# Two VectorE passes moved to GpSimd, and two reciprocal steps merged into one, in a three-layer attention and expert kernel

### What does this kernel compute?

```python
x = x + xattn0(_layernorm(x), ctx)           # 16 heads, softmax over 128 keys
x = x + ffn0(_layernorm(x))                  # shared experts + top 2 of 16 routed experts
x = x + xattn1(_layernorm(x), ctx)
x = x + block(_layernorm(x))                 # block as below

def block(x):                                # "L1_ffn"
    h = _ln(x, ln1_g, ln1_b)
    scores = jnp.einsum('bhqd,bhkd->bhqk', q, k) / hd ** 0.5
    attn = jax.nn.softmax(jnp.where(causal, scores, -jnp.inf), axis=-1)
    a = o @ Wo + bo + x
    h2 = _ln(a, ln2_g, ln2_b)
    ...
    return moe + a                           # top 2 of 8 experts
```

### Which lines change?

Three edits. The reciprocal over the 16 sums and the pass that repeats it 16 times become one reciprocal that reads the sums repeated and writes 256 columns; the reciprocal's old place, between the maxima of groups 0 and 1, is empty. Layer 1's second norm leaves VectorE, where it was one pass, and becomes two passes on GpSimd, each behind a small "stand" instruction, between the output bias and the spreading of the keys. The copy of xfT to xT_all in layer 0 moves to GpSimd for tiles 0 to 11 and stays on VectorE for the last four.

```diff
--- before.py
+++ after.py
@@ -141,7 +141,6 @@
         Pr = [sb(f"Pr{i}", [P, HG, P]) for i in range(2)]
         PT = [sb(f"PT{i}", [P, HG, P]) for i in range(2)]
         sums = [sb(f"sums{i}", [P, H]) for i in range(2)]
-        inv = [sb(f"inv{i}", [P, H]) for i in range(2)]
         rec = [sb(f"rec{i}", [P, D]) for i in range(2)]
         rbc = [sb(f"rbc{i}", [P, D]) for i in range(2)]
         On = [sb(f"On{i}", [P, DC, P]) for i in range(2)]
@@ -239,7 +238,6 @@
         s_T = sem("s_T")
         s_PT = sem("s_PT")
         s_PV = sem("s_PV")
-        s_inv = sem("s_inv")
         s_rec = sem("s_rec")
         s_R = sem("s_R")
         s_Re = sem("s_Re")
@@ -251,6 +249,7 @@
         s_ve2 = sem("s_ve2")
         s_rs2 = sem("s_rs2")
         s_xl = sem("s_xl")
+        s_cen = sem("s_cen")
         s_fT = sem("s_fT")
         s_fTe = sem("s_fTe")
         s_again = sem("s_again")
@@ -570,6 +569,17 @@
                 pool.tensor_tensor(rstd[p][:, :], var_eps[p][:, :], neg_half[:, :], ALU.pow).then_inc(s_rs, 1)
 
 
+            def normalise2(b, p):
+                t = NB + b
+                pool.wait_ge(s_rs2, t + 1)
+                wait(pool, s_xl, t)
+                stand(12)
+                pool.tensor_tensor(XL[:, b, :], X[:, b, :], mv2[p][:, 0:1].broadcast_to([P, D]), ALU.subtract).then_inc(s_cen, 1)
+                pool.wait_ge(s_cen, b + 1)
+                stand(13)
+                pool.tensor_tensor(XL[:, b, :], XL[:, b, :], rstd2[p][:, :].broadcast_to([P, D]), ALU.mult).then_inc(s_xl, 1)
+
+
             def rstd2_of(t, p):
                 pool.wait_ge(s_mv2, t + 1)
                 pool.tensor_tensor(var_eps2[p][:, :], mv2[p][:, 1:2], eps[:, :], ALU.add).then_inc(s_ve2, 1)
@@ -585,6 +595,10 @@
                                        Kt[p][:, c, :].unsqueeze(1).broadcast_to([P, 2, P]),
                                        pairmask[:, :].unsqueeze(2).broadcast_to([P, 2, P]),
                                        ALU.mult).then_inc(s_Kbd, 1)
+
+            def keep_turned(b, p):
+                pool.wait_ge(s_fTe, b + 1)
+                pool.tensor_copy(xT_all[:, :, bass.ds(b * P, P)], xfT[p][:, :, :]).then_inc(s_xall, 1)
 
             def add_out_bias(layer, b):
                 x = stream[layer]
@@ -624,6 +638,10 @@
 
                     pool.wait_ge(s_xn, t0 + b + 1)
                     add_out_bias(layer, b)
+                    if layer == 0 and neighbour(layer, b, -4) == layer:
+                        keep_turned(b - 4, p)
+                    if ended == 1:
+                        normalise2(at(b, -3), q)
                     if neighbour(layer, b, 1) is not None:
                         spread_keys(t0 + b + 1, q)
                     if ended == 2:
@@ -986,15 +1004,11 @@
                 wait(dve, s_PV, 2 * t + g // 2)
                 dve.tensor_copy(PT[g % 2][:, :, :].rearrange("p h k -> p (h k)"), ps_S[g][:, :]).then_inc(s_PT, 1)
 
-            def reciprocals(t, p):
+            def repeat_reciprocals(t, p):
                 dve.wait_ge(s_exp, NG * t + NG)
-                dve.reciprocal(inv[p][:, :], sums[p][:, :]).then_inc(s_inv, 1)
-
-            def repeat_reciprocals(t, p):
-                dve.wait_ge(s_inv, t + 1)
                 wait(dve, s_R, t - 1)
-                dve.tensor_scalar(rec[p][:, :].rearrange("p (h w) -> p h w", h=H),
-                                  inv[p][:, :].unsqueeze(2).broadcast_to([P, H, DH]), 1.0, None, ALU.mult).then_inc(s_rec, 1)
+                dve.reciprocal(rec[p][:, :].rearrange("p (h w) -> p h w", h=H),
+                               sums[p][:, :].unsqueeze(2).broadcast_to([P, H, DH])).then_inc(s_rec, 1)
 
             def heads_out(t, p):
                 dve.wait_ge(s_PV, 2 * t + 2)
@@ -1027,19 +1041,19 @@
 
 
             def normalise2(layer, b, p):
+                if layer == 1:
+                    return
                 t = NB * layer + b
                 dve.wait_ge(s_rs2, t + 1)
-                if layer != 1:
-                    f = NB * (layer // 2) + b
-                    wait(dve, s_fT, f - 1)
-                    wait(dve, s_kept, f - 1)
-                y = XL[:, b, :] if layer == 1 else xf[p][:, :]
-                dve.tensor_scalar(y, stream[layer][:, b, :], mv2[p][:, 0:1], rstd2[p][:, :],
+                f = NB * (layer // 2) + b
+                wait(dve, s_fT, f - 1)
+                wait(dve, s_kept, f - 1)
+                dve.tensor_scalar(xf[p][:, :], stream[layer][:, b, :], mv2[p][:, 0:1], rstd2[p][:, :],
                                   ALU.subtract, ALU.mult).then_inc(s_xl, 1)
 
             def logits_out(phase, b, p, ps=ps_F):
                 f = NB * phase + b
-                if phase == 0:
+                if phase == 0 and isinstance(b, int) and b >= NB - 4:
                     dve.wait_ge(s_fTe, f + 1)
                     dve.tensor_scalar(xT_all[:, :, bass.ds(b * P, P)], xfT[p][:, :, :], 1.0, None, ALU.mult).then_inc(s_xall, 1)
                 dve.wait_ge(s_lg, f + 1)
@@ -1245,7 +1259,6 @@
                     route(2 if places else 1)
                     maxima(t, 0)
                     if before is not None:
-                        reciprocals(t - 1, q)
                         if before2 is not None:
                             dve.wait_ge(s_res, t - 1)
                         probs_out(t - 1, 3)
@@ -1324,7 +1337,6 @@
                     dve.bn_aggr(mv2[p][:, :], stats2[p][:, :]).then_inc(s_mv2, 1)
 
                 route(1)
-                reciprocals(t, 1)
                 repeat_reciprocals(t, 1)
                 probs_out(t, 2)
                 residual(x, t - 1, NB - 2)
```

### Where does the old version spend its time?

How to read it: one execution, slowest core, us unless ns; L and a number is a source line. 1 busy time by engine, 2 the same in 40 slices (tenths; PEclk the granted TensorE clock), 3 DMA queues, 4 the chain that set the end, 5 groups by cost and what they waited for, 6 DMA issues and landing times.

```text
span 1068.1 us, 22936 instructions
## 1 busy us (share of the span) xinstructions
PE 926.1 (87%) x6714; PEld 735.8 (69%) x6715; DVE 559.7 (52%) x1412; ACT 568.7 (53%) x2252; POOL 416.5 (39%) x747
## 2 busy tenths in 40 slices
PE   5899998796888499999999999973469999999993
PEld 4678877564666377777777777752358888888882
DVE  2688888663333379999887878967001000101010
ACT  3678877410222177767787888861234443543442
POOL 4342325550322355646334433385243223233222
PEclk9999999798999699999999999995689999999997
DMA  7421231134656211111002200023474224344324
GB/s 213 140 90 51 74 109 45 53 128 141 185 166 190 83 46 36 41 33 41 2 2 90 100 11 14 12 88 123 102 207 114 40 32 111 59 115 98 66 40 108
DMA packets 69938, 90.78 MB, mean 85 GB/s; under 512 B 11556, under 2 KB 60780, under 8 KB 69804
## 3 DMA queue, kind: packets, MB, share of 16 engines
q0 software_dynamic: 17776, 42.63, 15.6%
q1 hardware_dynamic: 52092, 47.29, 14.4%
HBM read 53.23 MB, written 38.76 MB: 86 GB/s over the span
## 4 chain that ended last, share of the span: by engine, by line
PE 62%; DVE 8%; DMA 7%; issue 6%; SPq 5%; ACT 5%; POOL 5%; POOLq 0%; ACTq 0%; DVEq 0%
PE bank L1793 11%; PE bank L1802 11%; PE bank L1522 7%; PE bank L1536 6%; DMA room<-xg_d 4%; PE bank L1566 4%; PE bank L1550 4%; ACT Pr L817 3%; POOL xg_d L673 3%; PE bank L1499 3%; PE bank L1507 3%; PE bank L1492 2%; PE bank L1732 2%; DVE PT L987 2%; PE bank L1529 1%
## 5 line engine op out<-in xcount | busy, mean ns | idle before, releaser
L817 ACT ACTIVATE Pr<-bank,negm 128x128 f32<-128x128 f32 x768 | 274.6, 385 | 53.7 <-DVE negm L980 49.7
L817 ACT ACTIVATION_READ_ACCUMULATOR Pr<-bank,negm 128x1 f32 x768 | 171.2, 223 | 0.0
L1793 PE MATMUL bank<-room,w 128*128 128x256 f32 (+1 forms) x672 | 156.5, 362 | 14.7 <-issue 11.2
L1439 DVE TENSOR_TENSOR room<-bank,b_cur 128x512 f32<-128x512 f32 x21 | 14.5, 692 | 264.7 <-PE bank L1802 245.1
L1793 PEld LDWEIGHTS bank<-room,w 128*128 128x128 f32 x672 | 122.8, 195 | 33.2 <-issue 12.8
L980 DVE TENSOR_REDUCE negm<-bank 128x4 f32<-128x512 f32 x192 | 130.9, 683 | 27.9 <-PE bank L1522 12.4
L987 DVE COPY PT<-bank 128x512 f32<-128x512 f32 x192 | 130.0, 677 | 9.9 <-PE bank L1536 4.1
L1536 PE MATMUL bank<-ident,Pr 128*128 128x128 f32 x768 | 114.7, 278 | 10.6 <-ACT Pr L817 10.5
L1522 PE MATMUL bank<-room,Qt 32*128 32x256 f32 x768 | 109.1, 401 | 2.8 <-DVE PT L987 2.7
L1536 PEld LDWEIGHTS bank<-ident,Pr 128*128 128x128 f32 x768 | 88.9, 141 | 29.0 <-ACT Pr L817 16.8
L563 POOL TENSOR_TENSOR note<-eps 128x1 f32<-128x1 f32 x60 | 11.8, 196 | 217.6 <-DVE room L1444 150.1
(11 more groups left out here) (258 smaller groups left out, 1729.0 us busy)
## 6 DMA issues: line engine op xcount, KB each, us to landing
w<-in_L_ffn_e_w POOLq DMA_DIRECT2D x16, 1024.0 KB, 7.8
yg_d<-zeros SPq DMA_DIRECT2D x31, 256.0 KB, 2.5
room<-xg_d SPq DMA_DIRECT2D x22, 265.0 KB, 2.8
room<-xg_d SPq DMA_DIRECT2D x22, 256.0 KB, 2.9
yg_d<-room SPq DMA_DIRECT2D x21, 256.0 KB, 2.1
ctx<-in_ctx SPq DMA_DIRECT2D x32, 128.0 KB, 2.1
xg_d<-zeros SPq DMA_DIRECT2D x16, 256.0 KB, 2.2
xg_d<-zeros SPq DMA_DIRECT2D x8, 265.0 KB, 4.0
```

The costliest lines, as they stand in the source:

```text
L817: i = act.activation(Pr[g % 2][:, j, :], ps_S[g][:, P * j:P * j + P], ACT.Exp, bias=negm[g][:, j:j + 1], accum_out=sums[p][:, h:h + 1])
L1793: m = pe.matmul(ps_h[f % 4][:, 0:n], w1[p][:, c, P * f:P * f + P], xgT[:, c, 0:n], start=(c == 0), stop=(c == DC - 1))
```

### How long did it take before?

| | |
|---|---|
| median of 3 runs | 1065.59 us (1064.99 to 1067.67) |
| the profiled execution | 1069.96 us, span 1068.1 us |
| busy: TensorE, VectorE, ScalarE, GpSimd | 926.1, 559.7, 568.7, 416.5 us |
| VectorE busy, 440 to 520 us (layer 1) | 74.96 of 80 us |
| VectorE busy, 600 to 700 us (layer 2) | 83.56 of 100 us |
| GpSimd busy, the same two stretches | 42.92 and 37.60 us |

### What was expected?

An attention tile was taken as set by a loop through engines in order, so work added to VectorE mostly moves its end. Layer 2's 10 us, layer 0's 8 and layer 1's 2 made +20 us: 1,085 us, range 1,066 to 1,104.

### Faster or slower?

Run time went up by 1.1%.

The changed kernel takes 1081.21 us (median, 1076.77 to 1083.01) against 1066.63 us for the kernel before in the same comparison. The ratio is 1.0106 with a 95% interval of 1.0073 to 1.0138: slower by 1.1%, about 11 us. The prediction said slower, 1,085 us.

A forecast was written before the change was run, and what follows sets the result against it.

The forecast's parts named there:

- The reciprocal priced by its columns: All 48 attention tiles: the 256-column reciprocal takes 1,540 ns at 5.4 ns a column, replacing 541 ns, 1.0 us more per tile.
- The other side: Each tile loses a 0.25 us VectorE pass and layer 1 the norm; about 1,056 us; chance of faster 0.09.
- Layer 0, predicted 8 us slower: Layer 0: 12 tiles at 0.7 us plus 4 at 1.0 us, 12 us, less perhaps 4 us taken by gaps.
- Layer 2, predicted 10 us slower: Layer 2: 1.0 us more on VectorE less a 0.4 us idle gap, about 0.6 us in each of 16 tiles.
- Layer 1, predicted 2 us slower: Layer 1: the 1.38 us norm leaving VectorE pays for the reciprocal, but slowed passes and four losing tiles make +2 us.
- four weaker tiles: Layer 1: about 12 tiles get 0.4 us back, but four tiles lose; counted within the layer's +2 us.
- The feared slowing of VectorE's other norm, xn: Layer 1: two added GpSimd passes, nearer 0.8 us each, overlap and slow other VectorE passes; within the layer's +2 us.
- Keys spread later by GpSimd at no cost: Layer 1: keys spread near 507.7 us, wanted at 510.96 us, so 2 us more on GpSimd fits in that gap.

### Why the direction was right, and which terms were missed

The main cause is the merged reciprocal. On 256 columns it takes 1,742 ns where the small reciprocal and the repeating pass took 243 + 298 ns. Alone it made the kernel slower by 2.25% (1.75 to 2.75), 24 us; the moves to GpSimd alone made it faster by 0.35% (0.11 to 0.58), 3.7 us; together they came to 1.06% slower (0.73 to 1.38), 11 us. Where TensorE was already busy for the whole of a step, much of the longer reciprocal was absorbed by time in which VectorE had stood idle.

- **The reciprocal priced by its columns: right in kind, short by 0.2 us.** The prediction took 5.4 ns a column from shapes of 4 and 16 columns and got 1,540 ns. From 16 columns to 256 it is (1742 - 243) / 240 = 6.25 ns a column. The step from 4 to 16 columns was a poor base for 256.
- **The other side, a reciprocal that costs little more at 256 columns: did not happen.** It took 1,742 ns against 243 ns for 16 columns.
- **Layer 0, predicted 8 us slower: 7.8 us, and partly by luck.** The prediction counted 0.7 us a tile for most tiles, less 4 us for gaps, a guess that no row stood behind, so about 0.45 us a tile; the middle tiles grew by 0.58 us. The first eleven steps make 5.8 us. The other 2.0 us fall in the last four, where the mean granted clock of TensorE was 0.84 of full speed after the change and 0.96 before. It stood at the lower of its two levels, 1.2 GHz, from 172 to 174 us and from 196 to 204 us, where before the change it did so only from 192 to 194 us. The prediction had no such term, and no run separates how much of the 2.0 us is the clock. The merged reciprocal alone cost 10.4 us in this layer, also with a lower clock in those four steps, 0.88.
- **Layer 2, predicted 10 us slower: 4.6 us. This step failed.** The prediction held that what is added to VectorE mostly moves the end of a tile, because TensorE's weight load waits 0.33 us for the copy PT at 559.72 us in the tile that it read. Of 1.20 us added, only 0.21 us reached a middle tile. The wait was no sign of it, as TensorE's matmuls ran on until 559.79 us (the line below). In the middle tiles TensorE was busy all 10.96 us of a step and VectorE 8.84 us, so VectorE had time in hand. The prediction subtracted one gap of 0.41 us, read from a first tile. In the middle tiles, where the router's work is also on TensorE, the gap is 0.68 us, and it was filled. The prediction also took the rest of VectorE's list as fixed, but xf fell from 0.82 to 0.40 us, because it now starts behind GpSimd's addition and not under it. With GpSimd's passes delayed by 1.1 us, so that both norms lay under them, the early tiles of layer 2 went from 11.0 and 11.1 to 11.8 us, so this matters there; for the middle tiles it is argued from the timelines and not shown by that run. The small reciprocal's removal gave back nearly nothing: between the two maxima around it VectorE went on to wait for TensorE's transposes, so these starts lie 1.54 us apart before, and 1.54 and 1.48 us in turn after.

```profile
558.76 1.03 PE L1507 MATMUL bank<-aw2v,xcT 128*128 128x256 f32 x4
```

- **Layer 1, predicted 2 us slower: 2.5 us faster. This step failed in its sign.** The prediction had the norm's 1.38 us paying for the reciprocal, and then charged 2 us for slowed passes and four weaker tiles. With the norm gone the reciprocal costs almost nothing in this layer: 155.6 us against 155.0 us with the moves alone. The feared slowing of VectorE's other norm, xn, did not come: in the middle tiles it took 0.65 and 0.58 us in turn, and 0.40 and 0.95 us before.
- **Keys spread later by GpSimd at no cost: right.** In the tile looked at they were ready 1.6 us before the scores wanted them, and the changed kernel's trace has no instruction that waited for the spreading.

The total came close, 1,085 against 1,081 us, but the loss did not: 20 us were forecast, and it was 11 us by the ratio, 14.6 us between the medians and 9.9 us over the three attention layers. It came as near as it did because a reciprocal priced too low and savings left out lie on opposite sides.

The effects do not add: -3.7 and +24 us would be +20 us, and the kernel showed +11. Alone, the moves take work from an engine that has room: in layer 0 TensorE was already busy for all 10.35 us of a middle step and went on so, and the layer gained nothing, while layer 1, where TensorE had 0.7 us a step to spare, gained 3.2 us. With the long reciprocal in place TensorE has gaps in both, 0.95 and 1.6 us a step, and the same moves are worth 10.3 us in layer 1 (166.0 to 155.6) and 2.5 us in layer 0 (167.4 to 164.9).

That a norm on VectorE doubles under GpSimd is seen in the traces: 0.40 us free, 0.68 to 0.82 us under one GpSimd pass, 1.38 us under two. In the tiles looked at it ended about 0.15 us behind the GpSimd pass that it lay under: xf at 622.68 behind 622.52 us, and after the change xn at 628.78 behind 628.62 us. The Trainium skill, page "SBUF — State Buffer", section "Who interferes with whom", states that a tensor_scalar in a 2-port mode and a GpSimd instruction exclude each other for the whole instruction, and that whichever issues first blocks the other. These traces agree: the norms that start inside a GpSimd pass end just behind it.

### What carries over to other kernels?

Do a reciprocal on the narrowest operand and repeat the result with a cheap pass: 16 columns and a repeat took 0.54 us here, 256 columns 1.74 us. Work taken from an engine was worth little where another engine was busy for the whole of a step, and several times more where the first engine's list had grown so long that the other one had to wait. So look at the busy time of every engine in a step, and time the parts of a change separately and together. A wait of TensorE's weight load costs nothing while its matmuls are still running, as at 559.72 us here. When a list of passes on VectorE grows or shrinks, look at which of its passes then fall under GpSimd's wide ones, since each such overlap cost 0.3 to 1 us here.

### What did the runs show that was not expected?

A reciprocal of 256 float32 columns took 1,740 to 1,754 ns each of the 48 times in the changed kernel's trace, with GpSimd's passes beside it or not: it does not lengthen as the norms do. The statistics pass behind it takes 0.37 us, where behind the repeating pass it takes 0.42 us. And a delay of 1.1 us put on GpSimd lengthened a middle tile by only 0.08 us, since it freed one norm while it hit the other.
